# First two node tiles loaded in pieces of 112 and 13 rows, edge rows issued behind the weights, and an early ScalarE activation

### Which function is being tuned?

```python
# x: (1250, 512) float32; src, dst: 21250 edges, sorted by dst
xn = layernorm(x)                                    # rows
# graph layer
h = layer_norm(xn, gamma, beta)
summed = segment_sum(h[src], dst, num_segments=n)
out = relu(summed / max(cnt, 1) @ W_l.T + b_l + h @ W_r.T) + xn
# linear attention
qkv = xn @ qkv_weight.T
q, k, v = relu(q), relu(k), v                        # 16 heads
vk = einsum('bnhc,bnhd->bhcd', v_pad, k)
mix = (q @ vk / (q @ sum(k) + eps)) @ proj_weight.T + proj_bias
x = x + out + mix
x = x + ffn(layernorm(x))                            # 8 heads, top 16 of product keys, experts
```

### What was edited?

The rows of tile 0 and of tile 1 are each loaded by two DMAs, of 112 and of 13 rows, that count on the same semaphore; VectorE waits for both (32 instead of 16). The load of the edge rows moves from behind the first tile's rows to behind the fifth weight. ScalarE runs one activation on a column of ones as soon as the constants are ready, ahead of its wait for the small loads. So its table load stands there.

```diff
--- before.py
+++ after.py
@@ -158,6 +158,7 @@
         GT = hT1[:, :, :]
         nrm = sb("nrm", [T, 2 * H])
         ssq = sb("ssq", [T, H])
+        warm = sb("warm", [128, 1])
         minus_half = sb("minus_half", [128, 16])
         esum = sb("esum", [T, H])
         place_code = sb("place_code", [T, 2, TK])
@@ -236,13 +237,15 @@
         def _(sp):
             for counter in FROM_ONE:
                 sp.sem_inc(counter, 1)
-            sp.dma_start(xs[:, 0, :], x[0:T, :]).then_inc(x0_loaded, 16)
-            sp.dma_start(dst_f, dst_rows.rearrange("c (h t) -> c h t", h=2)).then_inc(edges_loaded, 16)
+            for a, b in ((0, 112), (112, T)):
+                sp.dma_start(xs[a:b, 0, :], x[a:b, :]).then_inc(x0_loaded, 16)
             for g in range(2):
                 sp.dma_start(wbig[:, g, :, :], w_first[:, g, :, :]).then_inc(first_loaded[g], 16)
-            sp.dma_start(xs[:, 1, :], x[T:2 * T, :]).then_inc(x1_loaded, 16)
+            for a, b in ((0, 112), (112, T)):
+                sp.dma_start(xs[a:b, 1, :], x[T + a:T + b, :]).then_inc(x1_loaded, 16)
             for g in range(2, 5):
                 sp.dma_start(wbig[:, g, :, :], w_first[:, g, :, :]).then_inc(first_loaded[g], 16)
+            sp.dma_start(dst_f, dst_rows.rearrange("c (h t) -> c h t", h=2)).then_inc(edges_loaded, 16)
             sp.dma_start(xs[:, 2:NT, :], x[2 * T:N, :].rearrange("(t p) d -> p t d", p=T)).then_inc(x_loaded, 16)
             sp.dma_start(ecol[:, 0:2 * NC], edge_cols).then_inc(ecol_loaded, 16)
             sp.dma_start(projT[:, :, :], w_proj).then_inc(proj_loaded, 16)
@@ -387,6 +390,8 @@
             act.dma_start(keys_raw, keys.rearrange("(o p) d -> p o d", p=128)).then_inc(keys_loaded, 16)
             act.dma_start(bqf, bq.rearrange("(h e) -> h e", h=H)).then_inc(bq_loaded, 16)
 
+            act.wait_ge(consts_ready, 1)
+            nc.scalar.activation(warm[:, :], ones[:, :], ACT.Identity)
             act.wait_ge(small_loaded, 16 * 3)
 
             def transposed(i, u):
@@ -647,10 +652,10 @@
                 dve.wait_ge(mm_ready, i * 5 + 4)
                 nc.vector.tensor_copy(vS, ps[0:T, 2, :]).then_inc(v_out, 1)
 
-            dve.wait_ge(x0_loaded, 16)
+            dve.wait_ge(x0_loaded, 32)
             both_norms(0)
             transposed(0, 0)
-            dve.wait_ge(x1_loaded, 16)
+            dve.wait_ge(x1_loaded, 32)
             iteration1(0, 0)
 
             chunk_ends()
```

### What did one profiled run look like?

The page is one execution under the profiler, slowest core; times in us unless marked ns, Lnnn a source line. Parts: engine busy times, 40 slices in busy tenths (PEclk is TensorE's granted clock), DMA queues, the critical chain, the costliest instruction groups (busy, mean ns, idle before and its releaser), DMA issues.

```text
span 1164.0 us, 17281 instructions
## 1 busy us (share of the span) xinstructions
PE 1013.8 (87%) x4922; PEld 668.4 (57%) x4923; DVE 872.9 (75%) x3032; ACT 338.8 (29%) x668; POOL 198.0 (17%) x263
## 2 busy tenths in 40 slices
PE   2989999989999999998898897989898989897606
PEld 1556565655555555544566665767676666675404
DVE  3433232078776676676989999999999999999991
ACT  1111111111111111113462625353535362625020
POOL 3022121000000000012332322222222222232000
PEclk9989999989999999999997878888878787878566
DMA  7500000040000000000000000000000000000000
GB/s 226 151 1 0 0 0 0 5 176 1 0 0 0 0 0 0 0 1 1 1 1 1 10 0 9 0 9 0 9 0 9 0 9 0 9 1 10 1 9 9
DMA packets 5921, 19.10 MB, mean 16 GB/s; under 512 B 469, under 2 KB 1223, under 8 KB 4485
## 3 DMA queue, kind: packets, MB, share of 16 engines
q1 hardware_dynamic: 4945, 17.97, 4.7%
q10 hardware_dynamic: 948, 0.79, 0.3%
HBM read 16.19 MB, written 2.56 MB: 16 GB/s over the span
## 4 chain that ended last, share of the span: by engine, by line
PE 58%; DVE 29%; issue 8%; ACT 2%; DMA 2%; POOL 1%; DVEq 1%; SPq 0%; ACTq 0%; POOLq 0%
PE ps L1018 10%; PE ps L1103 9%; PE ps L1173 9%; PE ps L1261 6%; PE ps L1116 6%; DVE arena L906 4%; PE ps L1043 3%; DVE side L845 3%; DVE arena L844 3%; PE ps L1208 3%; PE ps L1124 2%; DVE arena L901 2%; DVE side L840 2%; DVE side L849 2%; DVE side L852 2%
## 5 line engine op out<-in xcount | busy, mean ns | idle before, releaser
L1173 PE MATMUL ps<-wbig,xnT 128*125 128x512 f32 x320 | 169.2, 678 | 2.0 <-ACT xnT L456 2.0
L741 DVE TENSOR_SCALAR arena<-iotaN,ecol 125x1254 f16 x200 | 108.8, 544 | 65.5 <-PE ps L1103 38.3
L1261 PE MATMUL ps<-arena 128*128 128x16 f16 x1260 | 118.9, 243 | 30.8 <-issue 23.0
L1261 PEld LDWEIGHTS ps<-arena 128*128 128x128 f16 x1260 | 118.2, 232 | 36.6 <-issue 28.5
L1103 PE MATMUL ps<-arena 125*125 x600 | 116.7, 343 | 10.0 <-issue 7.4
L1173 PEld LDWEIGHTS ps<-wbig,xnT 128*125 128x125 f32 x320 | 68.9, 223 | 84.4 <-issue 82.0
L1208 PE MATMUL ps<-knT,side 128*125 128x256 f32 x320 | 84.8, 412 | 26.0 <-ACT side L477 26.0
L1103 PEld LDWEIGHTS ps<-arena 125*125 x600 | 80.7, 135 | 45.9 <-issue 27.1
L1116 PE MATMUL ps<-arena,side 125*125 125x512 f32 x200 | 88.5, 597 | 0.7 <-ACT side L432 0.7
L1208 PEld LDWEIGHTS ps<-knT,side 128*125 128x125 f32 x320 | 62.7, 201 | 43.3 <-issue 27.9
L332 POOL TENSOR_TENSOR side<-side 128x500 f32<-128x500 f32 x40 | 48.4, 1211 | 177.5 <-ACT side L477 177.5
(11 more groups left out here) (211 smaller groups left out, 1711.1 us busy)
## 6 DMA issues: line engine op xcount, KB each, us to landing
wbig<-in_w_first SPq DMA_DIRECT2D x5, 1024.0 KB, 19.8
wbig<-in_w_ffn SPq DMA_DIRECT2D x5, 1024.0 KB, 8.9
out<-gnn SPq DMA_DIRECT2D x10, 250.0 KB
xs<-in_x SPq DMA_DIRECT2D x1, 2000.0 KB
projT<-in_w_proj SPq DMA_DIRECT2D x1, 1024.0 KB, 16.8
up<-in_e_up SPq DMA_DIRECT2D x1, 1024.0 KB, 17.6
xs<-in_x SPq DMA_DIRECT2D x2, 250.0 KB
arena<-in_keys ACTq DMA_DIRECT2D x1, 256.0 KB, 12.5
```

The lines of the kernel that those rows point to most:

```text
L741: nc.vector.tensor_scalar(S1[:, ds(slot, 1), u, :].rearrange("p a n -> p (a n)"), iotaN[0:T, :], ecol[:, ds(first + n * GC + u, 1)], None, ...
L1173: nc.tensor.matmul(ps[0:T, j % 2, :], yT[:, k, :], WqT[:, j, k, :], start=(k == 0), stop=False)
L1261: last = nc.tensor.matmul(ps[:, 5 + q // 32, 16 * (q % 32):16 * (q % 32) + 16], Lh_flat[:, q::64], Hh[:, part, :, :, q].rearrange("p q a - ...
```

### How long did it take before?

| | |
|---|---|
| time, median of 3 runs | 1166.07 us (1165.95 to 1166.87) |
| the profiled execution's own time | 1165.77 us |
| its span | 1164.0 us |
| PE busy | 1013.8 us (87%) |
| DVE busy | 872.9 us (75%) |
| ACT busy | 338.8 us (29%) |
| POOL busy | 198.0 us (17%) |
| DMA | 19.10 MB in 5921 packets |
| chain that ended last | PE 58%, DVE 29%, issue 8%, ACT 2%, DMA 2% |

### Did it help?

About level: a run takes 0.21% less time than it did.

The changed kernel takes 1162.63 us (median of 22 runs, 1159.94 to 1165.76) against 1165.12 us for the kernel before on the same chips (22 runs, 1162.73 to 1166.87): ratio 0.9979, with a 95% interval of 0.9971 to 0.9986, written [0.9971, 0.9986] below. It is 2.5 us faster; 6.3 us had been forecast.

The account below looks back on a forecast made before the run. TensorE's wait for the first tile's chain was taken to bound the start: minus 1.28 us (table load) and minus 5.0 us (rows' landing) give minus 6.3 us, 1166.07 to 1159.8 us, between 1157.2 and 1162.6 us.

Parts of the forecast that it names:

- The table load: ScalarE's table load, starting only once the transposes are there, leaves the chain to TensorE's first product: minus 1.28 us, called sure.
- The landing of the rows: First tile's load in pieces of 112 and 13 rows spreads over nearly all DMA engines: minus 5.0 us, landing at 8.6 us.
- the allowance for other traffic: Rows share the engines with the weights and ScalarE's queue, so the landing was put at 8.6 us, not near 6 us.
- The weights: First weights, at 17.3 us in the old order, come somewhat earlier and bind the first product by no more than 0.2 us.
- The second tile and the edge rows: Second tile's slack of 6.5 us covers the shift; edge rows are read only after the first tile, far behind their landing.
- The shift reaches the end whole: Later work hangs on TensorE and VectorE in turn, so the whole minus 6.3 us should reach the kernel's end.
- the rival: At the start, broadcasts hold up rows, bias loads bind GpSimd, a second wait opens; only the table load counts: about 1165.5 us.

### Why was the prediction wrong in size and right in sign?

**Main cause of the outcome.** The kernel is 2.5 us faster (1162.63 against 1165.12 us) because the first tile's rows land earlier in two pieces (VectorE starts at 11.01 us instead of 13.59 us) and because ScalarE's table load of 1.28 us no longer stands behind the transposes: TensorE's first product starts at 19.50 us instead of 23.36 us. It is not 6.3 us faster for two reasons. The first product is only 3.86 us earlier, as two bias broadcasts hold the rows up (with them behind the rows VectorE starts at 5.59 us); that is 2.4 us of the 3.8 us missed. The other 1.4 us are missed behind the first product, where TensorE's pace changes in steps.

**The table load: right.** Forecast 1.28 us. From the last transposes' start to ScalarE's first scaling it takes 1.19 us now (16.76 to 17.95 us) where it took 2.48 us (19.34 to 21.82 us, with the load of 1.28 us between): 1.29 us. The Trainium skill, "ScalarE: Activation LUTs", section "What ACT_TABLE_LOAD costs", gives about 1283 ns for the load and about 1380 ns for a drain beside it, for a switch to a different set of functions. The trace agrees on the load and shows no drain: the scaling started 1.30 us after the start of the load (20.52 and 21.82 us), where ScalarE had been idle, and at 596.43 us, right behind other work of ScalarE, the next operation follows 1.29 us after the start of such a load.

**The landing of the rows: right in direction, mis-sized.** This is the first step that failed. The forecast put VectorE's start at 8.6 us, 5.0 us earlier; it is 11.01 us, 2.58 us earlier. With the tiles loaded whole again it was 14.16 us, so the pieces do bring it. The term that was mis-sized is the allowance for other traffic. The forecast scaled the whole load's 11 us by five engines of sixteen, which gave a landing near 6 us, and took 8.6 us as the middle, with no row behind it. It is not the middle either: half way between 13.59 and 6 us lies 9.8 us, by which the same sum gives a gain of 5.1 us and a time of 1161.0 us. So about half of the 2.4 us missed at the landing is that slip, and the rest is traffic that weighs more than half.

With all other loads held back VectorE started at 5.3 us. That this is near the scaled 6 us is partly luck: at the 115 GB/s that five engines moved in these traces, the 250 KB of a tile are an estimated 2.2 us, so that most of the whole load's 11 us cannot have been its own five engines. It was the other loads, and among them the forecast weighed weights and ScalarE's queue alike. With the weights held until the rows had landed the start was 9.81 us, with the keys' load behind the rows 10.60 us (from 11.01 us, within the scatter), but with only the two bias broadcasts behind the rows 5.59 us, the weights and the keys still in the way. That the broadcasts cause it is shown; how they do is argued. They have 125 rows each, and in the kernel with the weights held the DMA engines were busy at a share of 0.31 from 6 to 9 us, five of sixteen, while the rows had not landed; they counted as landed at 9.67 us, as that traffic ended. So a tile that is spread over all engines would have a share on the five that carry the broadcasts, and the last share would set the landing. Whether its packets waited there or only the report that they had landed, these traces do not separate. The Trainium skill, "DMA: Bandwidth & Descriptors", section "Why a DMA increments its semaphore by 16 and not by 1", states that a load uses the largest number of engines up to 16 that divides the outer sizes of its source and of its destination, and that one issued by SyncE or ScalarE takes the lowest-numbered ones. By that rule it is 5 for 125 rows, 16 for 112 and 13 for 13. The share of 0.31 agrees with the 5; that it is the same five for every such load no run here shows directly, but the run with the broadcasts moved fits it.

**The weights: right.** The first product was to wait for them by no more than 0.2 us. ScalarE's output released the first product, and the weights' median from issue to landing fell from 19.8 to 14.0 us.

**The second tile and the edge rows: right.** Neither was to open a wait. VectorE ends the second tile's work at 23.98 us and TensorE wants it at 32.18 us; VectorE never waits for the edge rows.

**The shift reaches the end whole: wrong in the profiled pair.** This is the second step that failed. In the two profiled executions the changed kernel is 3.86 us ahead at the first product, and its span is 2.7 us shorter (1161.3 for 1164.0 us); the medians are 2.5 us apart. The way there has four steps, the first three each behind a stretch in which TensorE was idle.

- The first 16 records of matmuls take 9.41 us for 8.74 us, and the lead falls to 3.19 us. The granted clock reads 1.00 in both, so the cause is open. It comes again: 8.74 and 8.89 us in the two traces that have the table load on the chain, and 9.38 to 10.05 us in the eight that don't.
- Eight records at the third tile take 4.62 us at a granted clock of 0.78 for 5.97 us at 0.60, and the lead grows to 4.55 us. This comes again as well: 5.97 and 6.05 us in the same two traces, 4.60 to 4.93 us in the other eight.
- Eight records at the start of the second stage take 6.67 us at 0.55 for 5.65 us at 0.65, and the lead falls to 3.53 us. With the idle stretch of 4.05 us ahead of them filled with matmuls, in both kernels, they took 3.60 us in both, and the lead crossed the stretch unchanged (5.00 to 4.99 us); the weights that were landing at 422 GB/s made no difference. So this step is the clock's, which in both kernels read 1.00 where the idle stretch began and 0.50 where it ended.
- In the third stage, between 596 and 640 us, the lead falls to 3.0 us, and to 2.7 us at the end. The granted clock over the 40 us ahead of the first store's copy is 0.79 before and 0.74 after; the cause was not isolated.

The third step is not shown to be the change's. Behind the same idle stretch of 4.05 us the eight records took 5.65, 6.67, 6.66, 5.13, 5.09, 5.12, 5.13 and 6.69 us in eight kernels, and the last two of these reach them within 0.07 us of each other (248.72 and 248.79 us). The Trainium skill, "TensorE: Matmul & The Clock Gate", section "What's actually happening", says that the activity window behind the gate runs freely and does not restart with a kernel, so that the moment of the change depends on where the first matmul falls in it. The traces agree so far as they go: 5.13 and 6.69 us at nearly the same distance from the kernel's start. And the change with the keys' load put behind the rows as well was 5.0 us faster than the kernel before, more than its lead of 4.33 us at the first product. So how much of a lead is lost on average, and by what, stays open; these traces show steps of 0.7 us and 1.0 us down and one of 1.4 us up.

**The price of the rival.** The prediction named, as its strongest rival, that the broadcasts and not the load's five engines hold the rows up, with a wait of GpSimd for the bias loads and one for the second tile or the edge rows beside it. Its first part came true in the main: with the tiles whole VectorE starts at 14.16 us, with the pieces behind the broadcasts at 11.01 us, with the pieces ahead of them at 5.59 us. But the pieces matter too, by 3.15 us; whole tiles ahead of the broadcasts were not run, so that the share of the five engines alone is open. The other two parts did not come: VectorE's result released GpSimd's first inverse root, and no new wait opened. So neither did the rival's end of 1165.5 us.

### What carries over to other kernels?

Splitting a load so that it spreads over all DMA engines helps only as far as those engines are free: look for other loads of the same awkward row count, on any queue, that were issued before it. Moving them behind the rows brought VectorE's start to 5.59 us here and still made the kernel slower (1178.82 us in one run), as GpSimd then waited 21.9 us for them; splitting them was not run. Find the floor of a landing with everything else held before giving an allowance for contention. A lead at the start can change at each idle stretch of TensorE on its way to the end, by 0.7 to 1.4 us in this pair of traces. So judge a gain of a few microseconds by medians of many runs, and don't read one profile's later steps as the price of the change.

### What did the runs show of the hardware that was not expected?

- Two broadcasts of 250 KB each, on another queue and issued 0.6 to 1.2 us earlier, delay a load of 250 KB by 5.4 us (VectorE's start at 11.01 us with them, 5.59 us without), while five weights of 1 MB issued behind it on its own queue, with the whole other queue held, delay it by 0.15 us (5.46 against 5.31 us), which is within the scatter of such starts.
- Holding the weights alone gave 1.2 us and ScalarE's queue alone 5.55 us, but both together 5.70 us and not 6.75 us: what the loads cost the rows does not add up by parts.
- The same eight records behind the same idle stretch take between 3.60 us (filled) and 6.69 us. Time by granted clock is 3.6 to 3.7 us in each (3.60 at 1.00, 5.13 at 0.71, 5.65 at 0.65, 6.67 and 6.69 at 0.55), so that the clock accounts for it.
